# A fused state-space and expert kernel: second norm's statistics on ScalarE, and consumers moved between steps

**Profiler page.** How to read it: one execution, slowest core, us unless ns; L and a number is a source line. 1 busy time by engine, 2 the same in 40 slices (tenths; PEclk the granted TensorE clock), 3 DMA queues, 4 the chain that set the end, 5 groups by cost and what they waited for, 6 DMA issues and landing times.

```text
span 1200.6 us, 14239 instructions
## 1 busy us (share of the span) xinstructions
PE 1080.2 (90%) x4468; PEld 627.7 (52%) x4468; DVE 839.2 (70%) x1227; ACT 682.4 (57%) x1228; POOL 683.1 (57%) x335
## 2 busy tenths in 40 slices
PE   9988899999889889899889986867799999999995
PEld 3333343434434335344443432323598899998884
DVE  5599899899999999999989999999223111111110
ACT  3677657657956866775675593453353444444440
POOL 6667556556776666676667676667325333433333
PEclk9999899799989999989979998978899999999998
DMA  2111311311231141142123114111869877888872
GB/s 69 51 37 53 89 48 40 88 56 57 75 97 46 53 119 56 42 102 73 60 61 97 60 38 130 56 53 48 202 153 210 202 192 194 203 201 195 192 169 21
DMA packets 92683, 119.64 MB, mean 100 GB/s; under 512 B 9970, under 2 KB 81090, under 8 KB 92608
## 3 DMA queue, kind: packets, MB, share of 16 engines
q1 hardware_dynamic: 75616, 94.16, 27.6%
q0 software_dynamic: 16992, 24.58, 10.9%
HBM read 92.87 MB, written 17.95 MB: 92 GB/s over the span
## 4 chain that ended last, share of the span: by engine, by line
issue 38%; PE 30%; POOL 18%; DVE 5%; DMA 5%; SPq 2%; ACT 1%; POOLq 0%; DVEq 0%; ACTq 0%
PE hp L1283 11%; PE yp L1300 11%; POOL hc L604 11%; POOL lists L587 3%; DMA du<-sp_one 3%; DVE hst L1519 2%; PE tr L1261 2%; POOL h_all L580 2%; PE y_ps L1162 2%; DVE dbu L1534 1%; DMA xt<-lists 1%; PE work L1114 1%; PE work L1068 1%; PE work L1067 1%; PE work L1085 1%
## 5 line engine op out<-in xcount | busy, mean ns | idle before, releaser
L604 POOL TENSOR_TENSOR hc<-hst,c_bc 128x1536 f32<-128x1536 f32 x128 | 441.5, 3449 | 249.5 <-DVE hst L1519 247.3
L1162 PE MATMUL y_ps<-hc,ident 128*128 128x512 f32 x768 | 386.1, 642 | 5.2 <-POOL hc L604 5.2
L1162 PEld LDWEIGHTS y_ps<-hc,ident 128*128 128x128 f32 x768 | 150.7, 204 | 185.7 <-issue 176.8
L867 ACT ACTIVATE decay_ps<-delta,a_neg 128x512 f32<-128x512 f32 x256 | 170.1, 683 | 104.0 <-DVE hst L1519 103.5
L635 POOL DMA_INDIRECT out<-ys,token x72 | 111.8, 1553 | 202.3 <-DVE ys L1750 74.8
L1534 DVE TENSOR_TENSOR dbu<-du,b_bc 128x1536 f32<-128x1536 f32 x128 | 221.5, 1730 | 3.8 <-PE b_bc L1146 3.7
L1750 DVE TENSOR_SCALAR ys<-yp,gate_c 128x192 f32<-128x192 f32 x72 | 27.1, 414 | 274.1 <-PE yp L1300 274.1
L987 ACT ACTIVATE xp<-tr,affine 64x256 f32<-64x256 f32 (+3 forms) x160 | 77.5, 536 | 150.3 <-PE tr L1261 149.7
L1519 DVE TENSOR_TENSOR_SCAN hst<-decay_ps,h_last,dbu 128x512 f32<-128x512 f32 x128 | 155.8, 1259 | 1.9 <-ACT decay_ps L867 1.8
L1283 PE MATMUL hp<-xp,w_sb 64*128 64x256 f32 (+1 forms) x1440 | 152.4, 363 | 0.0
L1300 PE MATMUL yp<-w_sb,hid 128*128 128x192 f32 x864 | 151.0, 331 | 1.0 <-DVE ys L1750 1.0
(11 more groups left out here) (223 smaller groups left out, 1086.2 us busy)
## 6 DMA issues: line engine op xcount, KB each, us to landing
c_bc<-c_scratch SPq DMA_DIRECT2D x64, 512.0 KB, 3.7
w_sb<-w SPq DMA_DIRECT2D x40, 576.0 KB, 5.6
w_sb<-w SPq DMA_DIRECT2D x40, 288.0 KB, 4.0
w_sb<-w SPq DMA_DIRECT2D x40, 192.0 KB, 4.0
xt<-lists SPq DMA_DIRECT2D x32, 197.0 KB, 5.0
du<-sp_one POOLq DMA_DIRECT2D x7, 768.0 KB, 8.3
delta<-du POOLq DMA_DIRECT2D x7, 768.0 KB, 5.8
w_sb<-w SPq DMA_DIRECT2D x40, 96.0 KB, 4.0
```

The costliest lines, as they stand in the source:

```text
L604: nc.gpsimd.tensor_tensor(hc[:, n % HS, :, :], hst[:, n % 2, :, :], c_bc[:, (n // CG) % 2, n % CG:n % CG + 1, :].broadcast_to([P, MT, CH]) ...
L867: nc.scalar.activation(decay(n, m), delta[:, s, m, :], ACT.Exp, scale=a_neg[:, m, n:n + 1]).then_inc(decay_ready, 1)
L1162: mm = nc.tensor.matmul(y_ps[:, m, :], ident[:, :], hc[:, n % HS, m, :], start=False, stop=(n == N - 1))
```

**Starting point.**

- time, median of 3 runs: 1198.72 us (1197.41 to 1203.25)
- profiled execution: 1202.77 us, span 1200.6 us
- granted TensorE clock, mean: 0.95
- busy, whole span: PE 1080.2 us (90%), DVE 839.2 (70%), POOL 683.1 (57%), ACT 682.4 (57%)
- busy in 448.90 to 540.00 us, about one chunk: DVE 87.53 us, PE 86.18, ACT 64.59, POOL 62.90
- DVE in 40 slices: `5599899899999999999989999999223111111110`

**Reference program.**

```python
h = one_hot(x) @ W                       # 4096 tokens, width 192
xn = layernorm(layernorm(h)) * ln_w + ln_b
xin, res = split(xn @ in_proj_w.T)       # 384 + 384
xin = silu(causal_conv4(xin) + conv_b)
dt, B, C = split(xin @ x_proj_w.T)       # 48, 16, 16
delta = softplus(dt @ dt_proj_w.T + dt_proj_b)
# for each of 16 states n, along the tokens:
#   s[n] = exp(delta * A[n]) * s[n] + delta * B[n] * xin ;  y += s[n] * C[n]
h = h + ((y + xin * D_param) * silu(res)) @ out_proj_w.T
z = layernorm(h)
tokens = layernorm(z) * gamma + beta
# each token goes to its two best of 8 experts, weighted by the softmax of those two
out = h + z + moe(tokens)                # w2[e] of silu(w1[e]), hidden width 768
```

**Patch.** The mean and variance of the second norm, for all chunks but the last, are made by ACT with accumulating activations (row sums in step 5, squares, logarithm and exponential in step 6) in place of DVE's BN_STATS and BN_AGGREGATE. ACT, and no longer DVE, copies the logits out of PSUM, in step 11. The residual adds on DVE go from steps 4 and 5 to 3 and 4, the next norm's shift from 4 to 2, `find_slots`, which reads the ranks, from 15 to 14, and `softplus_end` from 14 to 15. On PE the second norm's transposes go from step 9 to 8, the third dt projection from 8 to 9, and the router's product ahead of the last gate block. On ACT the normalised rows of the next chunk but one are made in step 3 (was 5), and the transposes are moved out in step 9 (was 11). The order of the two PSUM banks' uses and POOL's scatters follow.

```diff
--- before.py
+++ after.py
@@ -75,8 +75,8 @@
         before, after, later = ([(c - 1, u) for u in ("OUT0", "OUT1", "POST_TA", "POST_TB", "LOGITS", "RANKS")],
                                 [(c + 1, u) for u in ("CONV2", "RES0", "XP", "RES1", "DT0", "DT1", "DT2", "RES2")],
                                 [(c + 2, u) for u in ("TA", "TB", "IN0", "IN1", "IN2", "CONV0", "CONV1")])
-        order += (after[:1] + before[:2] + after[1:7] + before[2:4] + after[7:] + before[4:5] + later[:5]
-                  + before[5:] + later[5:])
+        order += (after[:1] + before[:2] + after[1:6] + before[2:4] + after[6:7] + before[4:5] + after[7:]
+                  + later[:5] + before[5:] + later[5:])
     order = [(c, u) for c, u in order if 0 <= c < NCH]
     assert len(order) == len(set(order))
     numbers = {use: (i % 2, i // 2) for i, use in enumerate(order)}
@@ -89,7 +89,7 @@
 USE, USES_OF_WORK1 = number_uses()
 
 
-SCATTERS = {0: (0,), 4: (1, 2), 12: (3,), 13: (4, 5, 6), 14: (7,)}
+SCATTERS = {0: (0, 1), 9: (2,), 12: (3,), 13: (4,), 14: (5, 6, 7)}
 
 
 def pre_use(c, what):
@@ -149,6 +149,8 @@
         row_sum = sb("row_sum", [P, TPC])
         neg_mean = sb("neg_mean", [P, TPC])
         square_sum = sb("square_sum", [P, TPC])
+        post_neg_mean = sb("post_neg_mean", [P, TPC])
+        post_sum = sb("post_sum", [P, TPC])
         gain = sb("gain", [P, TPC])
         vec = sb("vec", [P, 8 + MT * (TAPS + 3 + N)])
 
@@ -166,6 +168,9 @@
         sums_done = sem("sums_done")
         mean_done = sem("mean_done")
         squares_done = sem("squares_done")
+        out_added = sem("out_added")
+        post_sums_done = sem("post_sums_done")
+        post_mean_done = sem("post_mean_done")
         pad_ready = sem("pad_ready")
         scattered = [sem(f"scattered{k}") for k in range(2)]
         table_ready = sem("table_ready")
@@ -612,7 +617,7 @@
                             take_first_part(c + 1)
                         if n == 11:
                             add_terms(c + 1)
-                        if n == 12:
+                        if n == 13:
                             add_correction(c + 1)
 
             for c in range(NCH):
@@ -620,7 +625,7 @@
             pool.wait_ge(slots_ready, NCH)
             for k in range(2 * TPC):
                 scatter(NCH - 2, k)
-            layer_norm_power(pool, post_norm, NCH - 1)
+            layer_norm_power(pool, post_norm, 0)
             for j in range(NT):
                 if j == 2:
                     pool.wait_ge(slots_ready, NCH + 1)
@@ -844,12 +849,44 @@
                 nc.scalar.activation(pre_norm.rstd[:, 1, :], pre_norm.rstd[:, 1, :], ACT.Exp, scale=-0.5)\
                     .then_inc(pre_norm.rstd_done, 1)
 
-            def norm_power(w, k, turn):
-
-                act.wait_ge(w.var_ready, k + 1)
+            def post_row_sums(c):
+
+                act.wait_ge(out_added, 2 * c + 2)
+                if c > 1:
+                    act.wait_ge(scattered[c % 2], 16 * 2 * TPC * (c // 2))
+                settle(act, passed)
+                for i, h in enumerate(normed_rows(c)):
+                    last = nc.scalar.activation(row[:, c % 2, i, 0:D], h, ACT.Copy, accum_out=post_sum[:, i:i + 1])
+                last.then_inc(post_sums_done, 1)
+                act.wait_ge(post_sums_done, 2 * c + 1)
+                nc.scalar.mul(post_neg_mean[:, :], post_sum[:, :], -1.0 / D).then_inc(post_mean_done, 1)
+
+            def post_row_squares(c):
+
+                act.wait_ge(post_mean_done, c + 1)
+                settle(act, passed)
+                for i, h in enumerate(normed_rows(c)):
+                    last = nc.scalar.activation(row[:, c % 2, i, 0:D], h, ACT.Square, bias=post_neg_mean[:, i:i + 1],
+                                                accum_out=post_sum[:, i:i + 1])
+                last.then_inc(post_sums_done, 1)
+                act.wait_ge(post_sums_done, 2 * c + 2)
+                w = post_norm
+                nc.scalar.activation(w.var_eps[:, 0, :], post_sum[:, :], ACT.Copy, scale=1.0 / D, bias=EPS)
+                nc.scalar.activation(w.var_eps[:, 1, :], post_sum[:, :], ACT.Copy, scale=(1.0 + EPS) / D,
+                                     bias=EPS * EPS).then_inc(w.log_done, 1)
+                act.wait_ge(w.log_done, 2 * c + 1)
                 nc.scalar.activation(w.rstd[:, :, :], w.var_eps[:, :, :], ACT.Ln).then_inc(w.log_done, 1)
-                act.wait_ge(w.log_done, turn)
+                act.wait_ge(w.log_done, 2 * c + 2)
                 nc.scalar.activation(w.rstd[:, :, :], w.rstd[:, :, :], ACT.Exp, scale=-0.5).then_inc(w.rstd_done, 1)
+
+            def logits_out(c):
+
+                k, uses = post_use(c, "LOGITS")
+                act.wait_ge(filled[k], uses + 1)
+                nc.scalar.activation(prob[:, 0, :, :].rearrange("p i e -> p (i e)"), work[k][:, 0:TPC * E], ACT.Copy)\
+                    .then_inc(soft_step, 1)
+                act.wait_ge(soft_step, 2 * c + 1)
+                settle(act, freed[k])
 
             def scan_chunk(c):
                 s = c % 2
@@ -871,10 +908,12 @@
                     if not more and n == 3:
                         nc.scalar.activation(gres[:, s, :, :], gres[:, s, :, :], ACT.Silu).then_inc(silu_done, 1)
                         nc.scalar.preload_act_table_set(EXP_LN)
-                    if most and n == 5:
+                    if most and n == 3:
                         norm_rows(c + 2)
+                    if begun and n == 5:
+                        post_row_sums(c - 1)
                     if begun and n == 6:
-                        norm_power(post_norm, c - 1, c)
+                        post_row_squares(c - 1)
                     if c + 3 < NCH and n == 14:
                         row_sums(c + 3)
                     if 0 < c < NCH - 2 and n == 0:
@@ -908,9 +947,11 @@
                             softplus_minus(c + 1)
                         if n == 12:
                             last_part(c + 1)
-                    if begun and n == 11:
+                    if begun and n == 9:
                         post_norm_out(c - 1, 0)
                         post_norm_out(c - 1, 1)
+                    if begun and n == 11:
+                        logits_out(c - 1)
                     if begun and n == 13:
                         router_exp(c - 1)
                     if more:
@@ -1012,6 +1053,7 @@
                     post_norm_out(NCH - 1, 0)
                     add_residual(NCH - 1)
                 if j == 2:
+                    logits_out(NCH - 1)
                     nc.scalar.preload_act_table_set(EXP_LN)
                     router_exp(NCH - 1)
                     nc.scalar.preload_act_table_set(SILU)
@@ -1183,9 +1225,6 @@
                     if begun:
                         if n in (2, 3):
                             project_out(c - 1, n - 2)
-                        if n == 9:
-                            post_turn(c - 1, 0)
-                            post_turn(c - 1, 1)
                     if more:
                         if n == (4 if begun else 3):
                             project_in(c + 1, "RES0", MT)
@@ -1196,12 +1235,15 @@
                         if n == 7:
                             project_dt(c + 1, 0)
                             project_dt(c + 1, 1)
-                        if n == 8:
-                            project_dt(c + 1, 2)
-                        if n == 10:
-                            project_in(c + 1, "RES2", MT + 2)
+                    if begun and n == 8:
+                        post_turn(c - 1, 0)
+                        post_turn(c - 1, 1)
+                    if more and n == 9:
+                        project_dt(c + 1, 2)
                     if begun and n == 10:
                         route(c - 1)
+                    if more and n == 10:
+                        project_in(c + 1, "RES2", MT + 2)
                     if most:
                         if n == 11:
                             turn(c + 2, 0)
@@ -1418,23 +1460,24 @@
                     dve.wait_ge(freed[k], uses + 2)
                 settle(dve, passed)
                 layer_norm_stats(post_norm, normed_rows(c))
-                layer_norm_moments(dve, post_norm, c)
+                layer_norm_moments(dve, post_norm, 0)
 
             def post_norm_shift(c):
 
-                layer_norm_shift(dve, post_norm, c)
+                if c < NCH - 1:
+                    dve.wait_ge(post_norm.rstd_done, c + 1)
+                    nc.vector.tensor_tensor(post_norm.shift[:, :, :],
+                                            post_neg_mean[:, :].unsqueeze(1).broadcast_to([P, 2, TPC]),
+                                            post_norm.rstd[:, :, :], ALU.mult)
+                else:
+                    layer_norm_shift(dve, post_norm, c)
                 nc.vector.tensor_scalar(gain[:, :], post_norm.rstd[:, 0, :], 1.0, None, ALU.add)\
                     .then_inc(post_norm.shift_done, 1)
 
             def find_top(c):
 
```

(23 more changed lines are left out.)

**Predicted.** DVE, busy nearly all the time, bounds each scan chunk. 18 us lost less 5.5 saved gives 12.5 for five chunks, about 11 and 4 for the last two: 77 us, trimmed to 71; 1270 us, 8 in 10 within 1235 to 1290.

**Effect.** The edit cost 14.0% of the run time.

The changed kernel takes 1368.67 us (median of 4, 1363.27 to 1370.36) against 1198.07 us before: a ratio of 1.140, 95% interval 1.136 to 1.144. The profiled execution took 1363.27 us with a span of 1361.2 us, against 1202.77 and 1200.6.

The account below looks back on a forecast made before the run.

Parts of the forecast that it names:

- The distance rule: Scan stage: PE's step n waits for dbu of DVE's step n+1, so consumers one step nearer to PE wait.
- The first residual add: DVE step 3, right behind the product that PE's broadcast waits for: would wait about 5 us for the output projection.
- The second: The second pair of residual adds on DVE: waits at least for broadcast and projection, about 2.4 us.
- The transposes' 2.3: Transposes made in PE's step 8 and evicted by ACT in step 9: cost about 2.3 us a chunk.
- The third dt projection's 4.5: Projected in step 9, still evicted by ACT in 10: the next decay comes late for DVE, 4.5 us lost.
- The ranks' 3: The ranks read in DVE's step 14: about 3 us lost a chunk.
- The logits' 1.1: The logits copied by ACT in step 11: about 1.1 us lost a chunk.
- the sum of the new waits: All new waits of a chunk in the scan stage together: 18 us lost, against 5.5 us saved.
- The saving: Work taken off DVE and waits that go, in the scan stage: 5.5 us saved a chunk.
- The small waits near steps 4 and 5: DVE waits counted as saved, with the wait for the correction transfer about 1.2 us.
- The statistics' own term: Four BN_STATS of 347 ns and small followers taken off DVE: about 2.0 us saved a chunk.
- the trim: The total loss of 77 us over the chunks was cut to 71 us for overlaps.

**Why the direction was right and the size was wrong.**

**The main cause.** The change let five consumers read PE's results one step after PE makes them, where two steps had been kept: on DVE the residual adds and the reader of the ranks, on ACT the evictions of the second norm's transposes, of the third dt projection and of the logits. PE's step n starts behind the `dbu` product of DVE's step n+1, since the B broadcast has a single PSUM bank. DVE then waits for PE in its own step (residual adds, ranks), or for decays that stand in ACT's program order behind an eviction that waits for PE. DVE's waits in the scan stage grew from 25 to 192 us, and the kernel from 1198.07 to 1368.67 us. With one such move alone in the kernel before, the residual adds one step earlier, it took 1257.18 us; with the third dt projection alone one step later, 1241.16 us against 1199.43. With only the statistics moved to ACT it took 1187.23 against 1201.33 us, ratio 0.988 (0.985 to 0.991). With the statistics put back on DVE in the changed kernel it took 1371.05 us. So the loss belongs to the moves between steps, and not to ACT's added work. The two moves that were run alone make 56 and 42 of the 171 us. With only the reader of the ranks, `find_slots`, put back from step 14 to 15, the changed kernel took 1340.88 us, in two runs 14 us apart. The earlier transposes, the logits' copy on ACT and the new order of the PSUM banks' uses and of POOL's scatters were not run alone: what the first two cost is read from the waits, and a share of the last two is not excluded.

**The distance rule.** The forecast was that a consumer one step behind PE waits. The traces show the wait at all five places.

**The sizes at full clock.** The waits that follow are those of one chunk, from 428 to 519 us. In one run of the changed kernel PE was kept busy by added matmuls of zeros, which shows the waits nearly at full clock. The first residual add was forecast to wait about 5 us and measured 5.00. The second was forecast at 2.4 at least and measured 4.12, but 2.44 with PE kept busy. The transposes' 2.3 measured 1.88. The third dt projection's 4.5 measured 5.72, and 4.85 with PE kept busy. The ranks' 3 measured 4.31, and 3.64 with PE kept busy in this chunk. The logits' 1.1, for which the forecast gave no working, measured 4.53, and 2.97 with PE kept busy. So that term was too small by about 2 us in each of seven chunks at full clock too.

**What was missed: PE's clock behind the waits.** The step that failed is the sum of the new waits, 18 us a chunk. It took PE's durations from rows at full clock, and its waits as if they left PE as it was. A wait of DVE is one of PE too, through the broadcast. From the end of a wait of 3.33 us on (475 to 487 us) PE was granted 0.67 of its clock, and behind the next wait, of 4.04 us, 0.50 (487 to 492 us), which is its 1.2 GHz level. Six accumulation records took 5.32 instead of 2.74 us, and the eight pairs of the router's product 4.0 us (487.24 to 491.26) instead of the 2.4 us with PE kept busy. By this the logits' wait grew from 2.97 to 4.53 us, and the decays of step 8, which no term of the sum had, cost 2.48 us in this chunk and 9.3 in four chunks. This chunk lost 28.0 us to waits where 18.3 was forecast. With PE kept busy it lost 20.8 and the kernel took 1342.15 us. So the slower clock made about 7 of the 10 us missed in this chunk, and the terms that were too small at full clock the rest. The Trainium skill, "TensorE: Matmul & The Clock Gate", Part 1, says that the throttled state is the default and that activity releases the throttle. The trace of the changed kernel agrees: in 462 to 475 us, with PE busy in 9.89 of 13 us, the clock was 1.00, and behind the two waits it was 0.67 and 0.50.

**The first chunk was left out.** It has no norm of a chunk before, but it has a third dt projection for the chunk behind it, and DVE waited 4.99 us there. That is seven such waits and not six.

**The saving was put too high.** 5.5 us in each of seven chunks is 38.5 us. What came back is 16 to 20 us: 10 to 14 for the statistics, 1 for the logits' copy by the rows of before, 6.6 of waiting for the logits, and 4.0 of waiting for the correction (8.5 to 4.5), less 5.6 for `softplus_end`, whose seven additions took 18.1 us instead of 12.5. The small waits near steps 4 and 5 turned into larger ones. The statistics' own term, 2.0 us in seven chunks, was right in the kernel before, where they gave 14.1 us alone. In the changed kernel they were worth less: with them back on DVE its last gate product came 9.9 us later, by one profile of each.

**The sum.** New waits of 178 us (89.8 for decays, 60.4 for the projection, 22.7 for the ranks, 5.1 for the broadcast and the gate) less 16 to 20 give 158 to 162, against the 160.05 us by which the last gate product came later. The forecast had about 115 us of new waits less 38.5 saved, 77 us, trimmed to 71 for overlaps; the trim was the wrong way round, as the waits fed each other. Of the 63 us of waits that it missed, the matmuls of zeros remove 25 (153 us of new waits are left); the logits make about 14 more and the first chunk 5. The rest is not taken apart. The measured 1368.67 us lies beyond the upper bound of 1290.

**What to carry to other kernels.**

In a woven loop of in-order engines, write down for each consumer how many steps lie between it and its producer, and what starts the producer's step. If that is an instruction of the consumer's own next step, a distance of one can mean a wait in every round, here of 1.5 to 6.2 us; and work that an engine takes over should be tried alone first, since here it gave 1.2% that the moves around it buried.

When a forecast puts new waits on PE, price the matmuls behind them at the half clock as well. Here the waits added up to more than their terms, not to less.

**What the runs showed of the hardware.**

- Added matmuls of zeros, put where PE would wait, held its granted clock at 0.94 in the scan stage against 0.85, and in the one run of it the kernel took 1342.15 us instead of 1368.67, with more work in it.
- An operation of POOL held up one of DVE. `softplus_end` adds two SBUF operands on DVE; started at 518.90, while POOL's product of SBUF operands ran from 516.72 to 520.13, it took 2.85 us, and 1.76 us when it started behind POOL's product had ended (512.15 against 510.70, in the changed kernel with `find_slots` put back in step 15).

```profile
516.72 3.41 POOL L609 TENSOR_TENSOR hc<-hst,c_bc 128x1536 f32<-128x1536 f32 x1 [5.67 <-DVE hst L1564]
520.29 2.38 POOL L592 DMA_INDIRECT lists<-row,slot  x1 [0.16 <-issue]
```

The Trainium skill, "SBUF — State Buffer", section "SBUF: two separate sides", says that a DVE operation with two SBUF inputs and a GpSimd operation that reads SBUF exclude each other by a lock on a shared port pair. The trace agrees in size: the overlap was 1.23 us and the addition 1.09 us longer, while POOL's product, first to start, took 3.41 us, with all 128 of them between 3.41 and 3.46. The other additions of the changed kernel follow the same measure: overlaps of 0, 0.25 and 1.35 to 1.37 us gave 1.76, 1.85 and 2.97 us, and with `find_slots` back in step 15 no addition overlapped and all seven took 1.76 us. The first scatter behind it was long as well, 2.38 us where a later one took 0.98; why, no run here shows.
